# Heads scaled on GpSimd, the feed-forward bias as matmul rows, single output and value tiles, and new instruction orders in a decoder-layer kernel

## The chip, the cores and the metric

The kernel runs on one core of a Trainium2 chip. Its time is what one launch takes on the device, in microseconds (us). Five engines of the core take part: TensorE (PE in the profile, PEld its weight loads), VectorE (DVE), ScalarE (ACT), GpSimd (POOL) and SyncE (SP), which starts nearly all DMA transfers. Each engine works off its own list of instructions in order; semaphores tie the lists together.

## The reference

For each of 64 sequences of 256 tokens and 256 features, one pre-norm decoder layer in float32: causal self-attention with an ALiBi slope per head (16 heads of 16 features), cross-attention to 120 context rows, and a feed-forward part of three matrix products and a tanh.

```python
def attn(x, ...):                      # q, k, v = x @ W.T + b, per head
    scores = einsum('bhqd,bhkd->bhqk', q, k) * scale + alibi_causal
    out = einsum('bhqk,bhkd->bhqd', softmax(scores), v)
    return einsum('bld,ed->ble', out, Wo) + bo
def xattn(q, ctx, ...):                # the same without bias or mask, over ctx
    ...
def ffn(x, weight, aux_weight1, aux_weight2, bias):
    h = x @ weight @ aux_weight1 @ aux_weight2
    return tanh(h + bias)
x = x + attn(layernorm(x), ...)
x = x + xattn(layernorm(x), ctx_1024, ...)
x = x + ffn(layernorm(x), ...)
```

## The kernel before

The unit of work is a sequence; one step handles one, and several sequences are in flight, each at another stage. What every engine does in step t, and in which order, is written in the table `ORDER`: an entry is (kind, offset, part) and means that the engine does this kind's part for sequence t + offset. `walk` unrolls the first and last steps and runs steps 6 to 61 as a hardware loop of two steps per turn. An engine's list has no other freedom: what waits holds up all behind it on that engine.

The stages of a sequence, by their names in the table:

- LN1, LN2, LN3: moments on DVE (`moments`, L969 and L973), the rest on POOL (`normalise`, L1125 to L1139); LN1_T and so on turn the result on PE (L530), and ACT and DVE split it in a high and a low float32r half.
- K, Q, XQ, V, OUT_PROJ, XOUT_PROJ, FFN: twelve 256-column matmuls each (L546, L560). Every second step also has CTX_T, XK for two sequences (L546); XV is done for each.
- Q_STACK, K_STACK, XQ_STACK: SP copies the halves into stacked tiles by DMA (L434). MAX (12 banks) and XMAX (8 banks): bf16 products on PE whose row maxima DVE reduces (L951, L959); MAX_T, XMAX_T turn the maxima, ACT copies them to `neg_rows` (L826), and a DMA puts them in the stacks (L442).
- SCORE (16 heads) and XSCORE (8 pairs): products on PE, exponentials on ACT (L789, L798).
- ATTEND and XATTEND, parts 0 and 1, on PE: probabilities times values, eight heads each, in the one `attend` bank of PSUM. On DVE, `heads` has four parts: 0 and 1 turn a bank into `turned` (L995), 2 takes the reciprocal of the row sums (L1004) and multiplies the heads by it into `normed` (L1006), 3 turns back (L1011). ACT then makes the high half (OUT_T or XOUT_T, L805) and POOL the low half (L1158); OUT_PROJ or XOUT_PROJ multiply them.
- `residual1` and `residual2` (L1047, L1053) add the residual on DVE; POOL has put the projections' biases on the residual before (X_BIAS, RES_BIAS, L1150).
- FFN ends with the bias on DVE (`ffn_bias`, L1059), tanh on ACT (L832), the last sum on POOL (`finish`, L1164, into `res`) and STORE on SP. LOAD_X (L400) fetches the sequence two further on into the `x_in` buffer that `residual1` has just read.

PSUM banks go round in rings (`RINGS`: max 3, score 2, attend 1, misc 2); a bank is taken once the semaphore in `GIVEN_BACK` says that its last user is done.

## Time and profile before

| | |
|---|---|
| median of 3 runs | 2281.48 us (2278.8 to 2284.31) |
| profiled execution | 2281.68 us, of which the span is 2280.0 us |
| mean granted TensorE clock | 0.984 |
| PE, DVE, ACT, POOL busy | 90%, 80%, 55%, 38% of the span |

Busy shares are means over the whole span. PE's matmuls overlap and their ends are modelled, so 90% busy is not 90% of what PE could do. The granted clock stands in tenths of the full 2.4 GHz; in the loop it is 1.00. The views read below are the timeline of one engine (start, length, engine, line, names, in brackets the idle time before it and what ended it), the groups by line, the chain of work that ended last, and the DMA transfers with their time from issue to landing.

### The profile page before, as it was taken

What the parts mean: (1) busy time and instruction counts of PE and PEld (TensorE: products, weight loads), DVE (VectorE), ACT (ScalarE), POOL (GpSimd) and SP (SyncE); (2) the same over time, 40 slices, a digit from 0 to 9 for tenths busy, and PEclk for the clock granted to TensorE, in tenths of its full rate; (3) what the DMA queues carried; (4) which work ended last, traced back from release to release, by engine and by line L of the source; (5) the groups of instructions that cost most, each with busy time, mean ns of one, the idle gap of its engine ahead of it and who ended that gap; (6) DMA issues with size and microseconds to landing.
All of it is one profiled execution on the core that took longest, in us unless ns stands there. A gap on an engine that the chain in (4) does not pass through costs nothing.

```text
span 2280.0 us, 63391 instructions
## 1 busy us (share of the span) xinstructions
PE 2047.2 (90%) x20552; PEld 1708.4 (75%) x20552; DVE 1819.7 (80%) x3584; ACT 1242.6 (55%) x2682; POOL 874.4 (38%) x1500
## 2 busy tenths in 40 slices
...
GB/s 138 89 104 113 105 115 115 103 115 113 102 116 109 103 115 109 113 102 113 123 102 116 104 102 116 114 109 104 118 115 103 112 113 102 116 107 110 105 90 24
DMA packets 165321, 244.81 MB, mean 107 GB/s; under 512 B 20128, under 2 KB 88464, under 8 KB 162200
## 3 DMA queue, kind: packets, MB, share of 16 engines
...
q14 instruction: 18, 0.15, 0.0%
...
## 4 chain that ended last, share of the span: by engine, by line
PE 65%; POOL 10%; issue 9%; DVE 8%; ACT 4%; SPq 2%; DMA 2%; POOLq 1%; DVEq 0%; ACTq 0%
PE ps_misc L560 13%; PE ps_misc L546 12%; PE ps_attend L657 6%; PE ps_max L617 5%; PE ps_score L634 5%; PE ps_score L643 5%; PE ps_max L605 4%; PE ps_score L633 3%; POOL chain_t L1158 3%; PE ps_attend L675 3%; PE ps_attend L661 2%; DVE maxima_and_ident L951 2%; PE ps_misc L530 2%; POOL rstd_LN L1128 2%; PE ps_max L599 2%
## 5 line engine op out<-in xcount | busy, mean ns | idle before, releaser
L789 ACT ACTIVATE probs<-ps_score 128x384 f32<-128x384 f32 x1024 | 470.7, 493 | 279.3 <-PE ps_score L634 273.3
L951 DVE TENSOR_REDUCE maxima_and_ident<-ps_max 128x2 f32<-128x512 f32 (+1 forms) x768 | 480.6, 674 | 17.1 <-PE ps_max L605 13.0
L959 DVE TENSOR_REDUCE maxima_and_ident<-ps_max 128x4 f32<-128x480 f32 x512 | 316.0, 649 | 35.5 <-PE ps_max L617 32.9
L633 PE MATMUL ps_score<-q_stack,k_stack 128*128 128x128 f32 x1024 | 282.1, 276 | 66.8 <-ACT probs L789 59.4
L798 ACT ACTIVATE probs<-ps_score 120x512 f32<-120x512 f32 x512 | 293.4, 594 | 55.8 <-PE ps_score L643 43.9
L634 PE MATMUL ps_score<-q_stack,k_stack 128*128 128x256 f32 x1024 | 314.0, 335 | 0.0
L1164 POOL TENSOR_TENSOR res<-res,chain_n 128x512 f32<-128x512 f32 x64 | 82.0, 1281 | 580.9 <-ACT chain_n L832 580.9
L633 PEld LDWEIGHTS ps_score<-q_stack,k_stack 128*128 128x128 f32 x1024 | 195.5, 191 | 131.0 <-ACT probs L789 82.5
L643 PE MATMUL ps_score<-xq_stack,xk_stack 128*120 128x256 f32 x1024 | 231.7, 319 | 33.6 <-ACT probs L798 19.6
L1125 POOL TENSOR_SCALAR ve<-mv_LN 128x2 f32<-128x2 f32 x192 | 36.7, 191 | 538.3 <-DVE mv_LN L973 515.3
L1158 POOL TENSOR_TENSOR chain_t<-turned,chain_t 128x512 fp32r<-128x512 f32 x128 | 163.3, 1276 | 138.9 <-ACT chain_t L805 138.9
L643 PEld LDWEIGHTS ps_score<-xq_stack,xk_stack 128*120 128x120 f32 x1024 | 146.5, 185 | 85.5 <-ACT probs L798 55.7
L995 DVE STREAM_TRANSPOSE turned<-ps_attend 128x512 f32<-128x512 f32 x256 | 181.8, 710 | 27.5 <-PE ps_attend L661 17.5
L634 PEld LDWEIGHTS ps_score<-q_stack,k_stack 128*128 128x128 f32 x1024 | 196.3, 192 | 0.0
L605 PE MATMUL ps_max<-k_stack,q_stack 127*128 127x256 bf16 x1024 | 184.5, 281 | 7.0 <-DVE maxima_and_ident L951 7.0
L617 PE MATMUL ps_max<-xk_stack,xq_stack 127*128 127x120 bf16 x2048 | 167.7, 218 | 4.4 <-DMA xq_stack<-q_nat 2.7
L925 DVE TENSOR_TENSOR chain_t<-ps_misc,chain_t 128x512 fp32r<-128x512 f32 x128 | 88.5, 691 | 94.3 <-ACT chain_t L772 94.3
L657 PE MATMUL ps_attend<-probs,v_aug 128*32 128x256 f32 x2048 | 162.3, 384 | 1.1 <-ACT probs L789 1.1
L1139 POOL TENSOR_SCALAR chain_n<-res,rstd_LN,nmr_LN 128x256 f32<-128x256 f32 x256 | 140.3, 555 | 31.7 <-POOL nmr_LN L1134 31.7
L1128 POOL TENSOR_TENSOR rstd_LN<-ve,half 128x2 f32<-128x2 f32 x192 | 135.0, 703 | 16.0
L675 PE MATMUL ps_attend<-probs,xv_aug 120*32 120x256 f32 x2048 | 138.6, 388 | 1.0 <-ACT probs L798 1.0
L826 ACT ACTIVATE neg_rows<-ps_misc 32x128 fp32r<-32x128 f32 x128 | 34.3, 268 | 185.7 <-PE ps_misc L625 185.6
...
## 6 DMA issues: line engine op xcount, KB each, us to landing
k_stack<-k_nat SPq DMA_DIRECT2D x192, 256.0 KB, 3.8
q_stack<-q_nat SPq DMA_DIRECT2D x192, 256.0 KB, 5.0
xq_stack<-q_nat SPq DMA_DIRECT2D x192, 256.0 KB, 3.7
xk_stack<-scr_xk SPq DMA_DIRECT2D x192, 128.0 KB, 3.0
x_in<-in_x SPq DMA_DIRECT2D x64, 256.0 KB, 2.7
...
out_y<-res SPq DMA_DIRECT2D x64, 256.0 KB, 2.2
...
```

The lines of the kernel that those rows point to most:

```text
L546: mm = pe.matmul(bk[:, m, :], wt[w][:, k, m * P:(m + 1) * P], src_t(h, k), start=(k == 0 and n == 0), stop=(k == NB - 1 and n == 2))
L560: mm = pe.matmul(bk[:, m, :], src_t(h, k)[:, m * P:(m + 1) * P], wt[w][:, k, :], start=(k == 0 and n == 0), stop=(k == NB - 1 and n == 2))
L605: mm = pe.matmul(two[:, j, :], narrow(qs[0:SHIFT, h, P:T]), narrow(ks[0:SHIFT, h, :]), start=True, stop=True)
L617: mm = pe.matmul(bk[:, j * C:(j + 1) * C], narrow(xq_stack[0:SHIFT, h, qb * P:(qb + 1) * P]), narrow(xk_stack[0:SHIFT, b % 2, h, 0:C]), st ...
L633: pe.matmul(bk[:, P:T], ks[:, h, P:T], qs[:, h, P:T], start=True, stop=True)
L634: pe.matmul(bk[:, T:2 * T], ks[:, h, 0:P], qs[:, h, :], start=True, stop=True)\
L643: mm = pe.matmul(bk[0:C, j * T:(j + 1) * T], xk_stack[:, b % 2, h, 0:C], xq_stack[:, h, :], start=True, stop=True)
L657: pe.matmul(bk[32 * j:32 * j + 32, at:at + T], v_aug[b % 2][:, 0, h * VW:h * VW + 32], probs[:, h, P:3 * P], start=True, stop=False, skip_ ...
L789: act.activation(probs[:, h, :], bank_of("SCORE", i, b, h)[:, P:4 * P], ACT.Exp)\
L798: act.activation(probs[0:C, 2 * u:2 * u + 2, 0:T], blocks(bank_of("XSCORE", i, b, u))[0:C], ACT.Exp).then_inc(sem("xprobs_ready"), 1)
L951: dve.tensor_reduce(o, ins, AX.X, ALU.max, negate=True).then_inc(sem("max_taken"), 1)
L959: dve.tensor_reduce(neg_max["x"][:, 4 * g:4 * g + 4, qb], bk, AX.X, ALU.max, negate=True).then_inc(sem("xmax_taken"), 1)
```

## The change

- DVE's normalisation becomes two pieces: DVE takes the reciprocal into a new tile `shares`, and POOL does the multiplication (`scale`, kinds ATTEND and XATTEND in POOL's list). The turn back waits for POOL.
- The feed-forward bias is split in two float32r rows (a high and a low part) once at the start, and each of FFN's two blocks ends with one more matmul of two rows of ones by these rows. The DVE addition goes, and tanh reads PSUM.
- The finished sequence gets a tile of its own, `out_n`, which STORE reads; `residual1` therefore no longer waits for a store. The values `v_aug` are one tile instead of two. Small LayerNorm columns share one tile.
- The orders of all five engines are new. On SP, LOAD_X now stands ahead of XK_SAVE, and MAX_STACK ahead of XK_STACK. On PE, MAX 0 to 2 stand ahead of FFN, MAX 8 ahead of OUT_PROJ, XATTEND 0 behind MAX_T, and seven SCORE heads instead of six ahead of XOUT_PROJ.

```diff
     "SP": (
-        ("LOAD_CTX", 0, 0), ("XK_STACK", -1, 0), ("MAX_STACK", 0, 0), ("XQ_STACK", -1, 0),
+        ("LOAD_CTX", 0, 0), ("MAX_STACK", 0, 0), ("XK_STACK", -1, 0), ("XQ_STACK", -1, 0),
...
     "POOL": (
-        ("RES_BIAS", -2, 0), ("LN3", -2, 0), ("FFN", -2, 0), ("OUT_T", 0, 0), ("LN2", 0, 0),
-        ("X_BIAS", 1, 0), ("LN1", 2, 0), ("XOUT_T", -1, 0),
+        ("FFN", -2, 0), ("LN2", 0, 0), ("LN1", 2, 0), ("XATTEND", -1, 0), ("RES_BIAS", -1, 0),
+        ("XOUT_T", -1, 0), ("LN3", -1, 0), ("ATTEND", 1, 0), ("X_BIAS", 2, 0), ("OUT_T", 1, 0),
     ),
...
-    "FFN": ("ffn_taken", 1), "XV": ("xv_taken", 1),
+    "FFN": ("tanh_done", 1), "XV": ("xv_taken", 1),
...
-        v_aug = [sb(f"v_aug{p}", [P, NB, H * VW + HD]) for p in range(2)]
+        v_aug = sb("v_aug", [P, NB, H * VW + HD])
+        out_n = sb("out_n", [P, NB, D])
...
+        ffn_rows = sb("ffn_rows", [66, D], F32R)
...
+        ffn_ones = neg_rows[64:66, :].bitcast(F32R)
...
+        shares = sb("shares", [P, 32])
...
-                sp.dma_start(out[seq(i, b)].rearrange("(a p) d -> p a d", p=P), res[b % 2][:, :, :])\
-                    .then_inc(sem(f"stored{b % 2}"), 16)
+                sp.dma_start(out[seq(i, b)].rearrange("(a p) d -> p a d", p=P), out_n[:, :, :])\
+                    .then_inc(sem("stored"), 16)
...
-                                               stop=(k == NB - 1 and n == 2))
+                                               stop=(k == NB - 1 and n == 2 and kind != "FFN"))
+                        if kind == "FFN":
+                            mm = pe.matmul(bk[:, m, :], ffn_ones, ffn_rows[64:66, :], start=False, stop=True)
...
-                wait(act, "attended", 2, i, b - 1)
+                wait(act, "attended", 2, i, b)
...
-                wait(act, "ffn_taken", 1, i, b, 1)
-                act.activation(chain_n[:, :, :], chain_n[:, :, :], ACT.Tanh).then_inc(sem("tanh_done"), 1)
+                wait(act, "FFN_pe", 1, i, b, 1)
+                act.activation(chain_n[:, :, :], blocks(bank_of("FFN", i, b)), ACT.Tanh)\
+                    .then_inc(sem("tanh_done"), 1)
...
-                    dve.reciprocal(share, pairs[:, :, HD:HD + 1]).then_inc(sem(f"{name}_rsum"), 1)
-                    wait(dve, f"{name}_rsum", 1, i, b, 1)
-                    dve.tensor_tensor(scaled, pairs[:, :, 0:HD], share.to_broadcast([P, 32, HD]), ALU.mult)\
                         .then_inc(sem(taken), 1)
+                def share(i, b):
+                    wait(dve, taken, 2, i, b, 2)
+                    dve.reciprocal(shares[:, :].unsqueeze(2), pairs[:, :, HD:HD + 1])\
+                        .then_inc(sem(f"{name}_shares"), 1)
...
-                v = 16 * (b // 2)
-                if not isinstance(i, int) or v > 0:
-                    dve.wait_ge(sem(f"stored{b % 2}"), v if isinstance(i, int) else 16 * i + v)
+                wait(dve, "out_ready", 1, i, b - 1)
...
-            def ffn_bias(i, b, _):
-                wait(dve, "FFN_pe", 1, i, b, 1)
-                bk = blocks(bank_of("FFN", i, b))
-                dve.tensor_tensor(chain_n[:, :, :], bk,
-                                  bo["ffn"][:, :].unsqueeze(1).to_broadcast([P, NB, D]), ALU.add)\
-                    .then_inc(sem("ffn_taken"), 1)
...
+            def scale(name):
+                pairs = turned[:, :, :, :, :].rearrange("p u c e w -> p (u c e) w")
+                scaled = normed[:, :, :, :, :].rearrange("p u c e w -> p (u c e) w")
+
+                def f(i, b, _):
+                    wait(pool, f"{name}_shares", 1, i, b, 1)
...
+                    pool.tensor_tensor(scaled, pairs[:, :, 0:HD],
+                                       shares[:, :].unsqueeze(2).to_broadcast([P, 32, HD]), ALU.mult)\
+                        .then_inc(sem(f"{name}_scaled"), 1)
+                return f
...
-                pool.tensor_tensor(res[b % 2][:, :, :], res[b % 2][:, :, :], chain_n[:, :, :], ALU.add)\
+                wait(pool, "stored", 16, i, b)
+                pool.tensor_tensor(out_n[:, :, :], res[b % 2][:, :, :], chain_n[:, :, :], ALU.add)\
                     .then_inc(sem("out_ready"), 1)
```

What stands on DVE behind ATTEND's second half (a step without XK), before: turn, reciprocal, product, feed-forward bias, turn back, and then the reductions of MAX 0 to 7 and the residual.

```order
L995 STREAM_TRANSPOSE turned<-ps_attend 128x2x8x32
L1004 RECIPROCAL ps_attend<-turned 128x32
L1006 TENSOR_TENSOR normed<-turned,ps_attend 128x512
L1059 TENSOR_TENSOR chain_n<-ps_misc,bias_ffn 128x512
L1011 STREAM_TRANSPOSE turned<-normed 128x512
L951 TENSOR_REDUCE maxima_and_ident<-ps_max 128x4
L951 TENSOR_REDUCE maxima_and_ident<-ps_max 128x2 x2
```

The same place now:

```order
L1021 STREAM_TRANSPOSE turned<-ps_attend 128x2x8x32
L1027 RECIPROCAL shares<-turned 128x32
L978 TENSOR_REDUCE maxima_and_ident<-ps_max 128x4
L978 TENSOR_REDUCE maxima_and_ident<-ps_max 128x2 x2
L1032 STREAM_TRANSPOSE turned<-normed 128x512
L978 TENSOR_REDUCE maxima_and_ident<-ps_max 128x4
```

The product and the bias are gone from DVE, and three reductions stand between the reciprocal and the turn back.

DVE towards the end of the MAX reductions, before: the last three reductions, XATTEND's first turn, the moments of LN1, the low half of LN2_T, and XATTEND's second turn.

```order
L951 TENSOR_REDUCE maxima_and_ident<-ps_max 128x4
L951 TENSOR_REDUCE maxima_and_ident<-ps_max 128x2 x2
L995 STREAM_TRANSPOSE turned<-ps_attend 128x2x8x32
L969 BN_STATS st_LN<-x_in 128x6 x2
L973 BN_AGGR mv_LN<-st_LN 128x2 x2
L925 TENSOR_TENSOR chain_t<-ps_misc,chain_t 128x512
L995 STREAM_TRANSPOSE turned<-ps_attend 128x2x8x32
```

And now:

```order
L978 TENSOR_REDUCE maxima_and_ident<-ps_max 128x4
L978 TENSOR_REDUCE maxima_and_ident<-ps_max 128x2 x2
L996 BN_STATS cols<-x_in 128x6 x2
L1000 BN_AGGR cols<-cols 128x2 x2
L1021 STREAM_TRANSPOSE turned<-ps_attend 128x2x8x32
L952 TENSOR_TENSOR chain_t<-ps_misc,chain_t 128x512
L1021 STREAM_TRANSPOSE turned<-ps_attend 128x2x8x32
```

The moments of LN1 now stand ahead of XATTEND's first turn.

POOL from the end of LN2 to the low half that XOUT_PROJ needs, before (`x_in` with `bias_o` is X_BIAS, `chain_t` the low half):

```order
L1139 TENSOR_SCALAR chain_n<-res,rstd_LN,nmr_LN 128x256
L1150 TENSOR_TENSOR x_in<-x_in,bias_o 128x512 [waits LN1_done]
L1125 TENSOR_SCALAR ve<-mv_LN 128x2 [waits LN1_moments]
L1128 TENSOR_TENSOR rstd_LN<-ve,half 128x2 [waits LN1_small]
L1130 TENSOR_TENSOR mr<-mv_LN,rstd_LN 128x2 [waits LN1_small]
L1134 TENSOR_SCALAR nmr_LN<-mr 128x2 [waits LN1_small]
L1139 TENSOR_SCALAR self_n<-x_in,rstd_LN,nmr_LN 128x256 [waits LN1_small,LN1_T_pe]
L1139 TENSOR_SCALAR self_n<-x_in,rstd_LN,nmr_LN 128x256
L1158 TENSOR_TENSOR chain_t<-turned,chain_t 128x512 [waits XOUT_T_hi]
```

And now:

```order
L1150 TENSOR_SCALAR chain_n<-res,cols 128x256
L1136 TENSOR_SCALAR cols<-cols 128x2 [waits LN1_moments]
L1139 TENSOR_TENSOR cols<-cols 128x2 [waits LN1_small]
L1141 TENSOR_TENSOR cols<-cols 128x2 [waits LN1_small]
L1145 TENSOR_SCALAR cols<-cols 128x2 [waits LN1_small]
L1150 TENSOR_SCALAR self_n<-x_in,cols 128x256 [waits LN1_small,LN1_T_pe]
L1150 TENSOR_SCALAR self_n<-x_in,cols 128x256
L1181 TENSOR_TENSOR normed<-turned,shares 128x512 [waits XOUT_T_shares]
L1161 TENSOR_TENSOR res<-res,bias_xo 128x512 [waits LN2_done]
L1169 TENSOR_TENSOR chain_t<-turned,chain_t 128x512 [waits XOUT_T_hi]
```

X_BIAS has left this place; the scaling of XATTEND's heads and RES_BIAS have come in behind LN1.

## Rows read from the trace of the kernel before

**Rows 1.** The page: busy time, share of span and instructions of each engine.
```profile
PE 2047.2 (90%) x20552; PEld 1708.4 (75%) x20552; DVE 1819.7 (80%) x3584; ACT 1242.6 (55%) x2682; POOL 874.4 (38%) x1500
```

**Rows 2.** The page: chain of work that ended last, by engine.
```profile
PE 65%; POOL 10%; issue 9%; DVE 8%; ACT 4%; SPq 2%; DMA 2%; POOLq 1%; DVEq 0%; ACTq 0%
```

**Rows 3.** One line's instructions (L1047): duration min/median/max in ns, first to last start.
```profile
L1047 DVE TENSOR_TENSOR res<-ps_misc,x_in x64: 680/691/692, 105.9 to 2220.7; 128x512 f32<-128x512 f32 x64
```

**Rows 4.** Timeline of DVE, one step: start, us, engine, line, names.
```profile
1005.23 0.72 DVE L995 STREAM_TRANSPOSE turned<-ps_attend 128x512 f32<-128x512 f32 x1 [0.20 <-PE ps_attend L661]
...
1006.37 0.69 DVE L1006 TENSOR_TENSOR normed<-turned,ps_attend 128x512 f32<-128x512 f32 x1
1006.98 0.68 DVE L1059 TENSOR_TENSOR chain_n<-ps_misc,bias_ffn 128x512 f32<-128x512 f32 x1
1007.58 0.70 DVE L1011 STREAM_TRANSPOSE turned<-normed 128x512 f32<-128x512 f32 x1
1008.20 4.83 DVE L951 TENSOR_REDUCE maxima_and_ident<-ps_max 128x4 f32<-128x512 f32 x8
1013.16 0.69 DVE L1047 TENSOR_TENSOR res<-ps_misc,x_in 128x512 f32<-128x512 f32 x1
...
1017.50 0.70 DVE L995 STREAM_TRANSPOSE turned<-ps_attend 128x512 f32<-128x512 f32 x1
1018.13 0.71 DVE L969 BATCH_NORM_STATS2 st_LN<-x_in 128x6 f32<-128x256 f32 x2
```

**Rows 5.** Timeline of PE, two steps.
```profile
1003.66 0.64 PE L657 MATMUL ps_attend<-probs,v_aug 128*32 128x256 f32 x8
...
1018.86 0.66 PE L530 MATMUL ps_misc<-maxima_and_ident,chain_n 128*128 128x128 f32 x4 [0.60 <-ACT v_aug L811]
1019.44 1.07 PE L675 MATMUL ps_attend<-probs,xv_aug 120*32 120x256 f32 x16
...
1024.71 0.33 PE L633 MATMUL ps_score<-q_stack,k_stack 128*128 128x128 f32 x1 [1.00 <-ACT probs L789]
...
1025.69 0.38 PE L560 MATMUL ps_misc<-w_xo_hi,chain_t 128*128 128x256 f32 x1
...
1031.90 0.28 PE L546 MATMUL ps_misc<-self_t,w_q_lo 128*128 128x256 f32 x1
...
1040.21 0.40 PE L599 MATMUL ps_max<-k_stack,q_stack 127*128 127x128 bf16 x4
...
1053.76 1.07 PE L675 MATMUL ps_attend<-probs,xv_aug 120*32 120x256 f32 x16
...
1059.79 0.39 PE L560 MATMUL ps_misc<-w_xo_hi,chain_t 128*128 128x256 f32 x1
...
1070.81 0.64 PE L657 MATMUL ps_attend<-probs,v_aug 128*32 128x256 f32 x8
```

**Rows 6.** Chain in order of time: one FFN, twelve matmuls.
```profile
1038.94 1.43 PE ps_misc L560 x12
```

**Rows 7.** Timeline of POOL, one step.
```profile
1009.64 1.28 POOL L1158 TENSOR_TENSOR chain_t<-turned,chain_t 128x512 fp32r<-128x512 f32 x1
...
1017.59 1.09 POOL L1139 TENSOR_SCALAR chain_n<-res,rstd_LN,nmr_LN 128x256 f32<-128x256 f32 x2 [0.24 <-POOL nmr_LN L1134]
1018.65 1.27 POOL L1150 TENSOR_TENSOR x_in<-x_in,bias_o 128x512 f32<-128x512 f32 x1
...
1024.36 1.27 POOL L1158 TENSOR_TENSOR chain_t<-turned,chain_t 128x512 fp32r<-128x512 f32 x1 [1.38 <-ACT chain_t L805]
```

**Rows 8.** POOL by line: L1158's durations, and the power of two elements.
```profile
L1158 POOL TENSOR_TENSOR chain_t<-turned,chain_t x128: 1261/1275/1294, 97.6 to 2259.7; 128x512 fp32r<-128x512 f32 x128
L1128 POOL TENSOR_TENSOR rstd_LN<-ve,half 128x2 f32<-128x2 f32 x192 | 135.0, 703 | 16.0
```

**Rows 9.** DMA: time to landing of `x_in`, and the issues into `q_stack`.
```profile
DMA to landing us min/median/max: 2.6/2.7/5.7
q_stack<-q_nat SPq DMA_DIRECT2D x192, 256.0 KB, 5.0
```

More of the change, by code:

```diff
@@ L80 @@
[L80 to L84 removed]
+        ("SCORE", 0, 12), ("SCORE", 0, 13), ("XMAX", -1, 4), ("XMAX", -1, 5), ("SCORE", 0, 14),
```

127 lines of the change are left out of this document (71 added, 56 removed).

## The prediction

> **What bounds the kernel now.** I read the page's busy shares first. PE is busy 90% of the span, DVE 80%, ACT 55%, POOL 38% [rows 1]: no engine is full, so the time is set by how the lists of the engines meet. The chain of work that ended last says the same: PE holds 65% of it, POOL 10%, issue 9%, DVE 8% [rows 2]. `residual1` comes once per sequence, first at 105.9 and last at 2220.7 us [rows 3]: 2114.8 / 63 = 33.57 us per step, and two steps from ATTEND's second half to the same place take 1070.81 - 1003.66 = 67.15 [rows 5]. A saving per step therefore counts about 62 times.
>
> The timelines of PE and DVE then show two stretches per step. The first runs from ATTEND's second half (1003.66) to the end of XATTEND's second half (1019.44 + 1.07 = 1020.51), 16.85 us [rows 5]. In it DVE works nearly without a gap: turn, reciprocal, product, feed-forward bias, turn back from 1005.23 to 1008.20, eight reductions to 1013.03, `residual1` at 1013.16, later XATTEND's first turn at 1017.50 and LN1's moments at 1018.13 [rows 4]. PE runs ahead and waits for what comes back; at its end LN2_T stood idle 0.60 [rows 5]. I take DVE's row of work and the LayerNorm on POOL behind it as what sets the length of this stretch.
>
> The second stretch, from there to the next ATTEND, belongs to PE, with two holes ahead of XOUT_PROJ: 1.00 us for ACT's exponentials, and the wait for the low half, which POOL made from 1024.36 to 1025.63 [rows 5, 7]. From XATTEND's end to XOUT_PROJ it is 1025.69 - 1020.51 = 5.18 us, in the second step 1059.79 - 1054.83 = 4.96 [rows 5].
>
> **First stretch.** The product takes 1006.98 - 1006.37 = 0.61 us of DVE and the feed-forward bias 1007.58 - 1006.98 = 0.60 [rows 4]. Both leave. DVE goes from the reciprocal to MAX 0 at 1006.37 instead of 1008.20, and the turn back (1008.20 - 1007.58 = 0.62) stands three reductions later, so that MAX 3 and all behind it come 1.21 earlier. The turn back itself must not wait for POOL: three reductions of 4.83 / 8 = 0.60 cover 1.81, the scaling needs 1.28. Then the other edges. OUT_PROJ needs its low half: turn back from 1006.37 + 1.81 = 1008.18 to 1008.80, ACT's copy and POOL's row to about 1010.9, as before (1009.64 + 1.28 = 1010.92 [rows 7]). OUT_PROJ takes 1.43 [rows 6], so it ends at about 1012.4; DVE wants its result after nine reductions, at 1006.37 + 0.62 + 9 x 0.60 = 1012.4. LN2's result, ready on POOL at 1017.59 + 1.09 = 1018.68 [rows 7], comes at 1017.47 by the same shift. LN1's moments move ahead of XATTEND's first turn, and the turn (0.63) behind them, still ends where the two ended before less 1.21. XATTEND's second half can start at about 1019.44 - 1.2. I take 1.1 us per step. The extra work of PE here is two matmuls of 256 columns in FFN: no row shows one of two rows, so between 0 and the 1.43 / 12 = 0.12 of a full one [rows 6]; I take 0.12, 0.24 per step, beside PE's waits. Without that cover it costs 0.24 x 62 = 15 us.
>
> **Second stretch.** The product of XATTEND's heads moves from DVE (0.69 [rows 4]) to POOL. No row shows it there. The nearest is POOL's two-input row of the same size, 1275 ns, 1261 to 1294 over 128 instructions [rows 8]; I take 1.28. Bounds: 0.69 as on DVE, and 1.28 + 0.70 = 1.98, if its strided and repeated operands cost as much on top as the power of two elements does [rows 8]. It lies on the path from XATTEND to XOUT_PROJ: turn, reciprocal, POOL, turn back, ACT, POOL. Against DVE's 0.61 it adds 0.67 and two handoffs of some 0.1 less what is hidden: about 0.8. ACT already came some 0.3 late to this row in the first step (it was at XQ's high half) and hardly in the second, so the path grows by 0.5 to 0.75. PE does one score head more ahead of XOUT_PROJ, 384 columns at 1.43 / 12 / 256 each, 0.18. Net loss 0.3 and 0.55: I take 0.45 per step. POOL has X_BIAS (1018.65 to 1019.92 [rows 7]) out of LN1's way, so LN1 is done as the shares arrive; RES_BIAS behind the scaling fits beside the turn back and ACT's copy, also about 1.3 together.
>
> **Edits with no price.** Storing from `out_n`, one tile of values and the bank given back by tanh only change waits that are long over: V's copy stands a whole stretch behind the ATTEND that it now waits for. On SP, XK_SAVE behind LOAD_X and XK_STACK behind MAX_STACK each let one short queue of issues pass; their readers come in the next stretch. Start and end: three tiny DVE operations at the start, the longer hop and the saved bias at the end; 2 us in all.
>
> **New tight places.** LN1 stands earlier behind `residual1`, and LOAD_X, which fetches its input, goes only when `residual1` is done. Before, 1018.13 - 1013.16 - 0.69 = 4.28 us lay between them [rows 4]. Now MAX 8 (0.60) and XATTEND's turn (0.63) are gone from between: 3.05. The load lands 2.7 after issue, 2.6 to 5.7 [rows 9], plus a handoff of 0.2 like the one in [rows 4]: it fits by 0.15. And MAX 0 stands ahead of FFN: from Q's last matmul to MAX 0 there were 1040.21 - 1032.18 = 8.03 us [rows 5] for halves, issue and a landing of 5.0 [rows 9]. FFN's 1.43 leaves, two score heads and two XMAX banks (1728 columns, 0.80) come in: 7.4. PE's wait for this is new, 0 to 0.63; FFN, tanh and the rest of MAX are queued behind it. I take 0.3, hidden, because DVE comes to MAX 0 only 1.1 us after ATTEND.
>
> **The sum.** 1.1 - 0.45 = 0.65 per step, 62 steps: 40 us. 2281.68 - 40 + 2 = 2244 us. The profiled execution is 0.2 us above the median 2281.48, so nothing is corrected.
>
> **Rivals.**
> The second stretch loses nothing. ACT now has an exponential ahead of the copy that waits for POOL, and PE's 1.00 hole is there to be filled. Then 1.1 x 62 = 68: 2216 us. Against it: the path itself is longer than the hole's end.
>
> The first stretch is given back at `q_stack`. If PE, not DVE, is the later one at MAX 0, the full 0.63 counts: 0.65 - 0.63 = 0.02 per step, 2282 us: no change. For it: DMA landings there were just in time before. Against: DVE's 1.1 us.
>
> Slower: `x_in`. STORE used to go some 4 us ahead of LOAD_X (POOL was done with the last sum by 1009.64 [rows 7], `residual1` ended at 1013.85); now POOL does the low half first, and the sum ends at about 1012.2, so 256 KB go out as 256 KB come in. With a landing of 4.0 LN1 is 1.15 late, DVE stands, and XATTEND's second half with it: 1.1 - 1.15 - 0.45 = -0.5, 31 + 2 us more, 2315; with 5.0, the row of the crowded `q_stack` [rows 9], 2377. It decides from a landing of 3.5 us on.
>
> Slower: the offload blocks DVE. The Trainium skill, "Perfetto Trace Analysis", section "Optimizing Scalar/DVE Operations", warns that the two engines share a read port of SBUF, so that moving operations from one to the other might not help. As a mechanism here: DVE stands for the 1.28 of the first scaling, where MAX 0 and 1 are due. 1.1 - 1.28 - 0.45 = -0.63: 39 + 2 more, 2323 us. Against it: POOL's row at 1009.64 lies under eight reductions that go at 0.60 each [rows 4, 7], and its 128 lengths differ by 33 ns [rows 8].
>
> **Chances and range.** The forecast, 2225 to 2265 us: 0.52. Second stretch free: 0.15. `q_stack`: 0.17, half of it within 0.2%. `x_in`: 0.11. Blocked DVE: 0.05. What a measurement of this kernel can tell from no change is about 0.2%, 4.6 us. So faster 0.52 + 0.15 + 0.09 = 0.76, same 0.08, slower 0.16. The scaling's bounds move the sum by -0.59 x 62 = -37 and +0.70 x 62 = +43: 2207 to 2287. I take 2208 to 2290, which leaves out most of the slower cases and a tip of the fast one.
>
> **What would show it.** Right: DVE's reciprocal followed by a reduction at once, two steps in about 65.9 us, the first stretch near 15.7 and XATTEND to XOUT_PROJ near 5.7; scaling near 1.28 on POOL. Wrong: DVE idle ahead of LN1's statistics, released by the load of `x_in`; PE idle ahead of MAX 0 by more than 0.6, released by `q_stack`; reductions longer than 0.60 beside the scaling; a scaling far from 1.28. If `residual1` waits for OUT_PROJ instead of DVE, the first stretch was PE's or POOL's, and the 1.1 falls.

## The result: 1.2% slower

The changed kernel took 2306.82 us (median; 2306.57 to 2311.81), the kernel before 2280.57 in the same session (2278.80 to 2284.31). The ratio is 1.0116, with a 95% interval of 1.0103 to 1.0129. The prediction was 2244 us.

Shares of the engines and chain of the changed kernel, from its page; its mean granted clock is 0.967, where it was 0.984. The lines answer to [rows 1] and [rows 2]:

```profile
PE 2120.0 (92%) x20680; PEld 1762.8 (76%) x20680; DVE 1713.4 (74%) x3396; ACT 1202.4 (52%) x2683; POOL 1009.0 (44%) x1627
...
PE 62%; DMA 15%; ACT 6%; issue 4%; SPq 4%; POOL 4%; DVE 4%; ACTq 0%; POOLq 0%; DVEq 0%
```

The work moved as the change says: DVE is 106 us lighter, POOL 135 us heavier. But PE is 73 us busier, and only 128 matmuls were added. In the chain DVE's share fell from 8% to 4%, and DMA rose from 2% to 15%. So the chain now follows PE and the transfer into `q_stack`, which invites the conclusion that this transfer is the loss. Runs 5 and 8 speak against it: run 5 still has that wait and is faster than both kernels, and run 8 fills it and gains nothing.

Next `residual1` (L1065 now) by line, to be held against [rows 3], and the scaling on POOL:

```profile
L1065 DVE TENSOR_TENSOR res<-ps_misc,x_in x64: 676/687/693, 107.8 to 2242.3; 128x512 f32<-128x512 f32 x64
...
L1181 POOL TENSOR_TENSOR normed<-turned,shares x128: 1054/1059/1063, 98.2 to 2281.5; 128x512 f32<-128x512 f32 x128
```

The mean step is (2242.3 - 107.8) / 63 = 33.88 us, 0.31 more than before. The mean hides that the steps fall into two groups. The context's work comes in every second step, so the steps alternate: before, 32.91 and 34.22 us throughout. In the changed kernel they are 32.86 and 34.08, a pair of 66.94, slightly shorter than the 67.13 of before. But 17 of the 54 steps from the eighth on take some 1.5 us more (35.56 in place of 34.08, 34.33 in place of 32.86), 26.0 us in all. The balance: 31 pairs at -0.19 are -6, the long steps +26, a later start +1.9 and a longer tail +3.2 (from the last `residual1` to the end 62.5 us, before 59.3). That is 25; the span grew by 24.8.

So there are two questions. Why is an undisturbed pair only 0.19 us shorter, where 1.3 were forecast, and what are the long steps?

**The undisturbed step.** PE's timeline from MAX 0 through FFN (columns as in [rows 5]):

```profile
1016.51 0.40 PE L611 MATMUL ps_max<-k_stack,q_stack 127*128 127x128 bf16 x4 [0.60 <-DMA q_stack<-q_nat]
...
1017.12 0.37 PE L570 MATMUL ps_misc<-w_ffn_hi,chain_t 128*128 128x256 f32 x1
...
1017.81 0.28 PE L570 MATMUL ps_misc<-w_ffn_hi,chain_t 128*128 128x256 f32 x1
1018.01 0.38 PE L574 MATMUL ps_misc<-ffn_rows,neg_rows 2*128 2x256 f32 x1
1018.32 0.39 PE L570 MATMUL ps_misc<-w_ffn_hi,chain_t 128*128 128x256 f32 x1
1018.55 0.28 PE L570 MATMUL ps_misc<-w_ffn_lo,chain_t 128*128 128x256 f32 x1
...
1019.54 0.41 PE L611 MATMUL ps_max<-k_stack,q_stack 127*128 127x128 bf16 x4
```

FFN goes from 1017.12 to the start of MAX 3 at 1019.54: 2.42 us. Counted in the same way, from its first matmul to MAX 0 at 1040.21 [rows 5], it took 1.51 before (the chain's 1.43 of [rows 6] counts from the end of the matmul ahead of FFN to the end of FFN's last):

```profile
1038.70 0.36 PE L560 MATMUL ps_misc<-w_ffn_hi,chain_t 128*128 128x256 f32 x1
```

So FFN is 0.9 us longer. Around the two-row matmul, from 1017.81 to 1018.32, 0.51 us pass; two ordinary matmuls would take 0.24. DVE in the same stretch, to be held against [rows 4]:

```profile
1016.46 0.35 DVE L1027 RECIPROCAL shares<-turned 128x32 f32<-128x32 f32 x1
1016.95 1.89 DVE L978 TENSOR_REDUCE maxima_and_ident<-ps_max 128x4 f32<-128x512 f32 x3
1018.76 0.70 DVE L1032 STREAM_TRANSPOSE turned<-normed 128x512 f32<-128x512 f32 x1
1019.99 3.68 DVE L978 TENSOR_REDUCE maxima_and_ident<-ps_max 128x4 f32<-128x512 f32 x6 [0.53 <-PE ps_max L611]
1023.92 0.69 DVE L1065 TENSOR_TENSOR res<-ps_misc,x_in 128x512 f32<-128x512 f32 x1 [0.25 <-PE ps_misc L570]
```

A reduction follows the reciprocal at once, as predicted. But the row has two waits that the step read before does not have, 0.53 us at MAX 3, which stands behind FFN, and 0.25 at `residual1`. The first stretch, by PE:

```profile
1014.14 0.64 PE L669 MATMUL ps_attend<-probs,v_aug 128*32 128x256 f32 x8
...
1029.84 1.07 PE L687 MATMUL ps_attend<-probs,xv_aug 120*32 120x256 f32 x16
```

That is 1029.84 + 1.07 - 1014.14 = 16.77 us, where it was 16.85 and was to be 15.7.

**The long steps.** Windows of one of them, from the thin stretch ahead of XOUT_PROJ on. The columns are the window, its length, the busy time and number of instructions of PE, weight load, DVE, ACT and POOL, then the granted clock (1.00 is 2.4 GHz, 0.50 is 1.2 GHz), DMA share and GB/s:

```profile
1100.50:1102.50 2.00, 1.11 (x7) 0.71 (x6) 1.30 (x3) 2.00 (x7) 1.62 (x2) 1.00 0.06 16
...
1103.50:1106.70 3.20, 3.20 (x17) 3.20 (x16) 0.95 (x2) 0.29 (x1) 0.00 (x0) 0.50 0.63 150
```

PE is thinly busy from 1100.5 to 1102.5 (1.11 of 2.0 us), while ACT works without a gap: the scores ahead of XOUT_PROJ wait for its exponentials. Behind that the clock stands at half in the 3.2 us shown, through XOUT_PROJ and half of K. At half clock these do 1.6 us of work, so 1.6 are lost; the step is 1.5 longer. In the kernel before no window of 10 us between 200 and 2200 us shows a granted clock below 1.00; in the changed one 20 do.

The thin stretch alone does not decide it. These are the 4 us ahead of XOUT_PROJ in this long step, in a step of the same kind that kept its clock, and in the kernel before:

```profile
1099.20:1103.20 4.00, 3.01 (x22) 2.34 (x20) 1.65 (x4) 3.22 (x9) 3.56 (x3) 1.00 0.20 46
1032.26:1036.26 4.00, 3.02 (x22) 2.35 (x20) 1.63 (x4) 3.22 (x9) 3.56 (x3) 1.00 0.20 45
1021.69:1025.69 4.00, 2.90 (x23) 2.38 (x21) 2.48 (x5) 2.92 (x8) 2.42 (x4) 1.00 0.11 22
```

The first two are alike in every column, and only behind the first did the clock fall.

### The profile page after: what moved, and what is told of

The parts are those of the page before. It is cut to its first block, busy times and chain, and to the rows that moved or that the text cites. A ratio compares the mean times of both kernels' runs of the same rounds, so it can differ in the third digit from the quotient of the medians.

```text
span 2304.8 us, 63400 instructions
## 1 busy us (share of the span) xinstructions
PE 2120.0 (92%) x20680; PEld 1762.8 (76%) x20680; DVE 1713.4 (74%) x3396; ACT 1202.4 (52%) x2683; POOL 1009.0 (44%) x1627
## 4 chain that ended last, share of the span: by engine, by line
PE 62%; DMA 15%; ACT 6%; issue 4%; SPq 4%; POOL 4%; DVE 4%; ACTq 0%; POOLq 0%; DVEq 0%
PE ps_misc L570 18%; PE ps_misc L553 14%; DMA q_stack<-q_nat 13%; PE ps_attend L687 6%; PE ps_max L617 5%; PE ps_score L655 5%; ACT q_nat L794 4%; PE ps_max L611 4%; POOL chain_t L1169 4%; SPq L442 3%; PE ps_score L646 2%; DVE turned L1021 2%; PE ps_misc L583 2%; ACT chain_t L819 2%; PE ps_misc L574 2%
## 5 line engine op out<-in xcount | busy, mean ns | idle before, releaser
L1181 POOL TENSOR_TENSOR normed<-turned,shares 128x512 f32<-128x512 f32 x128 | 135.6, 1059 | 501.5 <-DVE shares L1027 499.6
L1136 POOL TENSOR_SCALAR cols<-cols 128x2 f32<-128x2 f32 x192 | 36.7, 191 | 511.1 <-DVE cols L1000 487.1
L655 PE MATMUL ps_score<-xq_stack,xk_stack 128*120 128x256 f32 x1024 | 199.9, 298 | 2.7 <-ACT probs L812 1.9
L617 PE MATMUL ps_max<-k_stack,q_stack 127*128 127x256 bf16 x1024 | 172.9, 280 | 0.4 <-DVE maxima_and_ident L978 0.4
L794 ACT ACTIVATE k_nat<-ps_misc,bias_k 128x256 fp32r<-128x256 f32 x128 | 53.7, 470 | 203.5 <-PE ps_misc L553 203.5
L1150 POOL TENSOR_SCALAR chain_n<-res,cols 128x256 f32<-128x256 f32 x256 | 140.2, 555 | 30.7 <-POOL cols L1145 30.7
L1032 DVE STREAM_TRANSPOSE turned<-normed 128x512 f32<-128x512 f32 x128 | 90.4, 706 | 76.7 <-POOL normed L1181 76.7
L846 ACT ACTIVATE chain_n<-ps_misc 128x512 f32<-128x512 f32 x64 | 38.2, 597 | 206.9 <-PE ps_misc L574 206.9
```

The costliest lines, as they stand in the source:

```text
L617: mm = pe.matmul(two[:, j, :], narrow(qs[0:SHIFT, h, P:T]), narrow(ks[0:SHIFT, h, :]), start=True, stop=True)
L655: mm = pe.matmul(bk[0:C, j * T:(j + 1) * T], xk_stack[:, b % 2, h, 0:C], xq_stack[:, h, :], start=True, stop=True)
```

## Theories and experiments

Theory "rows": the two-row matmul costs far more than its 0.12 us, on PE's path, and DVE waits for it. Theory "clock": the long steps come of PE's idle time in the thin stretch. Rival "landing": MAX 0 ahead of FFN exposes the transfer into `q_stack`, and this bounds the step. The prediction's own steps are tested with them: DVE's row sets the first stretch; the scaling on POOL costs the second stretch.

In the edits below, lines of `ORDER` are shortened to the entries that matter. All twelve runs, each held against the kernel before of its own session. A pair is two steps without long ones, from `residual1`'s starts (the sum of the lower quartiles of either kind of step); long steps are those over 1 us above it, of 54.

| kernel | median us | ratio, 95% interval | pair us | long steps |
|---|---|---|---|---|
| before | 2278.5 to 2281.9 | 1 | 67.12 | 0 |
| changed | 2306.8 | 1.0116 [1.0103, 1.0129] | 66.93 | 17 |
| 1 changed, full bias rows | 2274.5 | 0.9970 [0.9952, 0.9988] | 65.70 | 20 |
| 2 changed, fillers | 2274.3 | 0.9972 [0.9961, 0.9984] | 66.90 | 0 |
| 3 before, two-row bias | 2305.9 | 1.0113 [1.0090, 1.0136] | 67.89 | 0 |
| 4 before, full bias rows | 2270.6 | 0.9969 [0.9955, 0.9983] | 66.99 | 0 |
| 5 full rows and fillers | 2237.1 | 0.9811 [0.9794, 0.9829] | 65.68 | 0 |
| 6 new orders, fillers, bias on DVE | 2275.6 | 0.9970 [0.9958, 0.9981] | 66.83 | 0 |
| 7 changed, FFN ahead of MAX 0 | 2342.6 | 1.0281 [1.0256, 1.0305] | 68.66 | 13 |
| 8 as 5, FFN in halves | 2234.6 | 0.9799 [0.9783, 0.9816] | 65.70 | 0 |
| 9 as 5, Q sooner on ACT | 2248.4 | 0.9866 [0.9850, 0.9883] | 66.12 | 0 |
| 10 as 1, XATTEND's product on DVE | 2307.8 | 1.0129 [1.0112, 1.0146] | 66.6, see there | 28 |
| 11 as 5, the same with RES_BIAS late | 2237.5 | 0.9808 [0.9792, 0.9824] | 65.68 | 0 |
| 12 8 and 11 together | 2237.2 | 0.9809 [0.9793, 0.9826] | 65.71 | 0 |

### 1: the bias rows over all 128 rows

```diff
-        ffn_rows = sb("ffn_rows", [66, D], F32R)
+        ffn_rows = sb("ffn_rows", [P, D], F32R)
+        ffn_ones = sb("ffn_ones", [P, P], F32R)
...
-   mm = pe.matmul(bk[:, m, :], ffn_ones, ffn_rows[64:66, :], start=False, stop=True)
+   mm = pe.matmul(bk[:, m, :], ffn_ones[:, :], ffn_rows[:, :], start=False, stop=True)
```

> The changed kernel, with the two bias matmuls of each FFN over all 128 rows (a tile of ones, 126 rows of the bias tile zero) in place of rows 64 and 65 alone; the arithmetic is the same. Theory 'rows' (a matmul that uses two of the array's rows between full ones costs about 0.5 us on TensorE's path, where the prediction had 0.12): FFN goes from 2.42 to about 1.67 us, and as TensorE sets the first stretch the step gets up to 0.75 shorter, 46 us over 62 steps: about 2260. Rival 'landing' (MAX 0 behind q_stack sets the first stretch, whatever stands behind it): FFN is shorter but the time stays within 8 us of 2307. Rival 'clock' (the loss is the half-clock stretches): the time falls by less than 46 and the drops stay, about 17 of them.

It took 2274.5 us, and a pair 65.70 in place of 66.93: 0.61 a step. Some 20 steps stay long, as the expectation "clock" has it, so both losses stand side by side. What DVE waited for the MAX banks fell by 32 us, of the 38 that 62 steps gain. DVE's wait between 200 and 2200 us (total us, times, longest), in the changed kernel and then in this run:

```profile
DVE maxima_and_ident L978 <- PE ps_max L611: 46.6, 96, 0.6
```

```profile
DVE maxima_and_ident L980 <- PE ps_max L611: 14.7, 33, 0.7
```

PE's timeline of FFN in this run:

```profile
1001.98 0.37 PE L570 MATMUL ps_misc<-w_ffn_hi,chain_t 128*128 128x256 f32 x1
...
1002.67 0.28 PE L570 MATMUL ps_misc<-w_ffn_hi,chain_t 128*128 128x256 f32 x1
1002.79 0.28 PE L574 MATMUL ps_misc<-ffn_rows,ffn_ones 128*128 128x256 f32 x1
1002.91 0.28 PE L570 MATMUL ps_misc<-w_ffn_hi,chain_t 128*128 128x256 f32 x1
...
1003.75 0.41 PE L611 MATMUL ps_max<-k_stack,q_stack 127*128 127x128 bf16 x4
```

FFN takes 1003.75 - 1001.98 = 1.77 us, and the bias matmul goes at the pitch of the others, 0.12. The same sum over 64 times as many rows is 0.65 us an FFN cheaper, and the two full matmuls cost 0.25 over the 1.52 of twelve, which is the prediction's 0.24. The weight loads show where the time goes. First those of the changed kernel, then those of this run (PEld; the columns are those of the timeline):

```profile
1017.69 0.19 PEld L570 LDWEIGHTS ps_misc<-w_ffn_hi,chain_t 128*128 128x128 f32 x1
1018.01 0.18 PEld L574 LDWEIGHTS ps_misc<-ffn_rows,neg_rows 2*128 2x128 f32 x1
1018.32 0.19 PEld L570 LDWEIGHTS ps_misc<-w_ffn_hi,chain_t 128*128 128x128 f32 x1
```

```profile
1002.55 0.19 PEld L570 LDWEIGHTS ps_misc<-w_ffn_hi,chain_t 128*128 128x128 f32 x1
1002.67 0.19 PEld L574 LDWEIGHTS ps_misc<-ffn_rows,ffn_ones 128*128 128x128 f32 x1
1002.79 0.19 PEld L570 LDWEIGHTS ps_misc<-w_ffn_hi,chain_t 128*128 128x128 f32 x1
```

Run 1 also changes where the rows lie (two rows at partitions 64 and 65 became all 128) and gives the ones a tile of their own. Whether it is the number of rows or their place that costs, no run shows.

### 2: fillers in the thin stretch

```diff
+            def fill(i, b, n):
+                for _ in range(n):
+                    pe.matmul(blocks(banks["max"][0])[:, 0, :], w_hi["ffn"][:, 0, 0:P], w_hi["ffn"][:, 0, :],
+                              start=True, stop=True)
...
-        ("SCORE", 1, 3), ("SCORE", 1, 4), ("SCORE", 1, 5), ("SCORE", 1, 6), ("XOUT_PROJ", -1, 0),
+        ("SCORE", 1, 3), ("FILL", 1, 4), ("SCORE", 1, 4), ("FILL", 1, 4), ("SCORE", 1, 5), ("SCORE", 1, 6),
+        ("FILL", 1, 2), ("XOUT_PROJ", -1, 0),
```

> The changed kernel with ten more matmuls a step (4, 4 and 2, of 128 x 256 into a bank of the row maxima that is free there, never read) between SCORE 3, 4, 5 and ahead of XOUT_PROJ, where TensorE waits for ScalarE's exponentials; the result is unchanged. Theory 'clock' (the granted clock falls to half right behind this thin stretch in about 17 of 62 steps, at some 1.48 us each): the half-clock stretches between 200 and 2200 us go to nearly none and the time falls by up to 25 us, to 2282 to 2290. Rival (the clock falls for another reason, or the fillers displace real work): as many drops as before, and a time of 2307 or more.

The long steps are gone, the pair stays at 66.90, and the time falls by 32.5 us to 2274.3, more than the 25 expected. No window of 10 us between 200 and 2200 us has a clock below 1.00. Ten matmuls a step whose result nobody reads make the kernel faster. So PE's idle time in this stretch is needed for the drop: filled, it does not come. It is not enough: why the clock fell in one step of three, and never in the kernel before, whose stretch ahead of XOUT_PROJ has a hole of 1.00 us [rows 5], is open.

### 3 and 4: the bias rows in the old orders

The kernel before, with nothing changed but the bias: two rows in run 3, 128 rows in run 4, where the small columns also lie in one tile for want of room.

```diff
-        ("FFN", -2, 0), ("ATTEND", 0, 3), ("MAX", 1, 0), ("MAX", 1, 1), ("MAX", 1, 2),
+        ("ATTEND", 0, 3), ("MAX", 1, 0), ("MAX", 1, 1), ("MAX", 1, 2),
...
+                        if kind == "FFN":
+                            mm = pe.matmul(bk[:, m, :], ffn_ones, ffn_rows[64:66, :], start=False, stop=True)
```

> The kernel before with the feed-forward's bias as two rows on TensorE and VectorE's bias entry left out, all orders otherwise as they were. The prediction's step (VectorE's row sets the first stretch; 0.60 gained, 0.24 paid beside TensorE's waits): 0.4 to 0.6 a step faster, 2243 to 2256. Theory 'rows' (0.99 a step on TensorE's path, which sets this stretch as much as VectorE's): 0 to 0.4 a step slower, 2281 to 2305.

Run 3 took 2305.9 us, as theory "rows" expected (a little beyond its end): the two rows alone, in the old orders, cost 0.39 a step (67.89 against 67.12), although DVE is rid of 0.60.

> The kernel before with the feed-forward's bias as a matmul over all 128 rows, VectorE's bias entry left out, all orders as they were (the small columns lie together in one tile for want of room). The prediction's first step (VectorE's row sets the first stretch, and 0.60 off it is worth 0.5): 0.35 to 0.5 a step faster, 2250 to 2259. Rival (TensorE sets it as much as VectorE: 0.24 more on TensorE's path, nothing gained): no change or up to 0.15 a step slower, 2278 to 2290.

Run 4 took 2270.6, between the two expectations. The pair is only 0.13 shorter, 4 us in 31 pairs; the rest is outside the steps (`residual1` starts first at 95.9, not 105.9). So in the old orders 0.60 us off DVE, with 0.25 more on PE, is worth 0.07 a step. The first stretch got 0.38 shorter in steps without the context's work and 0.25 longer in those with it (16.87 to 16.49 and 17.64 to 17.89): FFN stands ahead of MAX 0 there, and in the latter PE's two more matmuls cost their full length. Full rows against two: 0.45 a step.

### 5: both together

> The changed kernel with both of the single edits: the bias matmuls over all 128 rows, and the ten filler matmuls a step. If the two losses stand side by side (the rows 1.19 us a pair of steps on TensorE's path, the drops of the clock 1.49 us each), a pair of steps takes 65.75 us throughout, and the time is about 2240 (2280.4 less 31 pairs of 1.38 us, and 1 to 4 more at the ends). Rival (one covers the other: a step that is shorter by the rows comes to the fillers sooner, and the wait for q_stack grows by as much): 2255 to 2274.

The two edits above in one kernel: 2237.1 us, ratio 0.9811, 3 us under the 2240 of the first expectation. Neither loss covers the other, and this version beats both kernels.

### 6: what the bias is worth off DVE, in the new orders

```diff
-        ("ATTEND", 0, 3), ("MAX", 1, 3), ("MAX", 1, 4),
+        ("ATTEND", 0, 3), ("FFN", -2, 0), ("MAX", 1, 3), ("MAX", 1, 4),
```

The bias tile, `ffn_bias` and the tanh in place come back with it, and the bias matmuls go.

> The changed kernel's orders with fillers, and the feed-forward's bias back on VectorE (its entry of 0.60 us behind ATTEND's turn back), no bias rows on TensorE. To be held against full rows and fillers (2237.1 us). The prediction's step (VectorE's row sets the first stretch, so 0.60 on it costs most of itself): 0.35 to 0.6 a step slower, 2259 to 2274. Rival (TensorE sets it, and loses 0.24 of bias matmuls): 0 to 0.24 a step faster, 2222 to 2237.

2275.6 us: 38.5 more than run 5, a little beyond the first expectation; a pair 1.15 longer, 0.58 a step. The prediction's first step holds in the new orders: 0.60 on DVE's row costs 0.58, though PE has two matmuls less. PE now waits for DVE's reductions, 26.7 us between 200 and 2200 us where it was 0.4 in run 5. Held against before, run 6 also prices the rest of the change (product off DVE, scaling on POOL, new orders, with fillers): (67.12 - 66.83) / 2 = 0.15 a step.

### 7, 8 and 9: is the landing of q_stack on the path?

Run 7 puts FFN back ahead of MAX 0, in the changed kernel:

```diff
-        ("XMAX_T", -1, 0), ("MAX", 1, 0), ("MAX", 1, 1), ("MAX", 1, 2), ("FFN", -2, 0), ("MAX", 1, 3),
+        ("XMAX_T", -1, 0), ("FFN", -2, 0), ("MAX", 1, 0), ("MAX", 1, 1), ("MAX", 1, 2), ("MAX", 1, 3),
```

> The changed kernel with FFN moved back ahead of MAX 0 to 2 in TensorE's order, the two-row bias matmuls kept. Theory 'landing' (TensorE waits 0.60 us a step at MAX 0 for q_stack's transfer, and TensorE sets this stretch): FFN fills the wait, the step gets up to 0.6 shorter, about 2270. Rival (the wait is covered: VectorE comes to MAX 0 late, as the prediction had it): no change, 2300 to 2310.

Neither came: 2342.6 us, a pair 1.73 longer than in the changed kernel. The wait for `q_stack` is gone, and DVE's timeline has another in its place:

```profile
1023.53 0.35 DVE L1027 RECIPROCAL shares<-turned 128x32 f32<-128x32 f32 x1
1025.59 1.89 DVE L978 TENSOR_REDUCE maxima_and_ident<-ps_max 128x4 f32<-128x512 f32 x3 [1.70 <-PE ps_max L611]
...
1028.02 3.64 DVE L978 TENSOR_REDUCE maxima_and_ident<-ps_max 128x4 f32<-128x512 f32 x6
```

DVE stands 1.70 us for MAX 0, and then works through without a gap. MAX 0 ahead of FFN is what lets DVE go on, and 0.6 us of wait on PE is cheap beside a whole FFN of 2.42.

Run 8 keeps that order and fills the wait with half of FFN, on top of run 5:

```diff
-        ("XMAX_T", -1, 0), ("MAX", 1, 0), ("MAX", 1, 1), ("MAX", 1, 2), ("FFN", -2, 0), ("MAX", 1, 3),
+        ("XMAX_T", -1, 0), ("FFN", -2, 0), ("MAX", 1, 0), ("MAX", 1, 1), ("MAX", 1, 2), ("FFN_B", -2, 0), ("MAX", 1, 3),
```

> The kernel with full bias rows and fillers (2237.1 us), with FFN in two halves on TensorE: the seven matmuls of the first half ahead of MAX 0, those of the second behind MAX 2 as now. Theory 'landing' (TensorE's wait of 0.27 to 0.60 us for q_stack at MAX 0 is on the path): the first half (0.84 us) fills the wait, all that stands behind MAX 2 comes 0.27 to 0.60 sooner, 0.3 to 0.45 a step, 2209 to 2219. Rival (VectorE's row binds from MAX 0 on, and gets MAX 0 by 0.24 to 0.57 later): 0 to 0.3 a step slower, 2237 to 2256.

PE's waits at MAX between 200 and 2200 us, in run 5 and then in run 8 (total us, times, longest; L613 in run 8 is L611):

```profile
PE ps_max L611 <- DMA q_stack<-q_nat: 26.4, 57, 1.7
```

```profile
PE ps_max L613 <- DVE maxima_and_ident L989: 16.5, 29, 0.8
...
PE ps_max L613 <- DMA q_stack<-q_nat: 0.5, 1, 0.5
```

The wait for `q_stack` falls from 26.4 to 0.5 us, and the pair is 65.70 in place of 65.68. The median is 2.5 us lower, within the intervals. PE now waits for DVE's reductions instead. So with full rows filling the wait is worth nothing, and "landing" falls there: DVE's row is as long beside it. (Half of FFN is 0.84 us and longer than the wait, so MAX 0 also comes a little later for DVE; this run does not part the two.) For the changed kernel itself no run settles it: there the wait of 0.60 us and the long FFN stand one behind the other ahead of MAX 3, for which DVE waits 0.53, so a sooner landing could have won some of that back. Run 7 does not tell, as it puts all of FFN ahead of MAX 0. The 13% of the span that the landing has in the chain of the changed kernel are true as a chain of releases; as a price they are not, since run 5 is 70 us faster with the wait still there.

Run 9 made `q_stack` itself sooner, on top of run 5:

```diff
-        ("SCORE", 0, 8), ("SCORE", 0, 9), ("Q", 1, 0), ("SCORE", 0, 10),
+        ("SCORE", 0, 8), ("Q", 1, 0), ("SCORE", 0, 9), ("SCORE", 0, 10),
```

> The kernel with full bias rows and fillers, with ScalarE's part of Q moved ahead of SCORE 9 (it waits there 0.74 us for the scores while Q's bank is full). Theory 'landing' (MAX 0 waits for q_stack's transfer, 0.60 us in a step without context work and 0.27 in one with, and this wait is on the path): q_stack lands about 0.7 sooner, the waits go, and a pair gets up to 0.87 us shorter, 27 us: 2213 to 2225. Rival (VectorE's row is next, 0.33 us behind, or the exponentials of SCORE 9 hold up ATTEND 0 by what Q gains): 0 to 10 us.

2248.4 us, slower than run 5: the wait fell from 26.4 to 5.7 us between 200 and 2200 us, and the pair grew by 0.44. The chain of run 9, in order of time (start, length, what), goes through ACT at this place:

```profile
1144.24 0.47 ACT q_nat L801
1144.70 0.39 ACT probs L810
1145.63 0.57 PE ps_attend L669 x8
```

An exponential, now behind Q's copy, holds up ATTEND 0.

### 10 and 11: the product back on DVE

```diff
                     dve.reciprocal(shares[:, :].unsqueeze(2), pairs[:, :, HD:HD + 1])\
                         .then_inc(sem(f"{name}_shares"), 1)
+                    if kind == "XATTEND":
+                        wait(dve, f"{name}_shares", 1, i, b, 1)
...
+                        dve.tensor_tensor(normed[:, :, :, :, :].rearrange("p u c e w -> p (u c e) w"),
+                                          pairs[:, :, 0:HD], shares[:, :].unsqueeze(2).to_broadcast([P, 32, HD]),
+                                          ALU.mult).then_inc(sem(f"{name}_scaled"), 1)
...
-        ("LN1", 2, 0), ("XATTEND", -1, 0), ("RES_BIAS", -1, 0),
+        ("LN1", 2, 0), ("RES_BIAS", -1, 0),
```

> The changed kernel with full bias rows (so beside the 2274.5 us of that run) and XATTEND's product back on VectorE behind its reciprocal, as before; ATTEND's stays on GpSimd, no fillers. The prediction's step (the scaling on GpSimd costs the second stretch about 0.45): XATTEND's end to XOUT_PROJ is 0.4 to 0.5 shorter, 25 to 30 us. Theory 'clock' adds that the hole ahead of XOUT_PROJ, which the hand-over made longer, is what brings the drops: with it shorter they go as well, up to 30 us more. Rival (the hole comes of the new order of TensorE, which has seven scores there): the drops stay, and VectorE's 0.61 us delays XQ: 2260 to 2275.

2307.8 us, 33 slower than run 1, which none of the three expected. Its steps without a long one are 32.8 and 33.8 us, a pair of 66.6, and 28 of 54 are long, by 39 us. From XATTEND's end to XOUT_PROJ the mean is 5.75 us, where run 1 has 5.32, and one row explains it; why more steps are long is not shown apart. DVE and POOL at XATTEND's product in run 10, then in run 11:

```profile
1126.82 1.28 POOL L1170 TENSOR_TENSOR res<-res,bias_xo 128x512 f32<-128x512 f32 x1
1126.87 1.78 DVE L1035 TENSOR_TENSOR normed<-turned,shares 128x512 f32<-128x512 f32 x1
```

```profile
1105.52 0.69 DVE L1041 TENSOR_TENSOR normed<-turned,shares 128x512 f32<-128x512 f32 x1
...
1108.25 1.29 POOL L1184 TENSOR_TENSOR chain_t<-turned,chain_t 128x512 fp32r<-128x512 f32 x1 [2.75 <-ACT chain_t L826]
1109.49 1.29 POOL L1176 TENSOR_TENSOR res<-res,bias_xo 128x512 f32<-128x512 f32 x1
```

In run 10 POOL's RES_BIAS starts 0.05 us ahead of the product and ends at 1128.10; the product ends at 1128.65, 0.55 later. Run 11 puts RES_BIAS behind XOUT_T on POOL (with fillers):

```diff
-        ("LN1", 2, 0), ("RES_BIAS", -1, 0), ("XOUT_T", -1, 0), ("LN3", -1, 0),
+        ("LN1", 2, 0), ("XOUT_T", -1, 0), ("RES_BIAS", -1, 0), ("LN3", -1, 0),
```

> The kernel with full bias rows and fillers (2237.1 us, a pair of steps in 65.7), with XATTEND's product back on VectorE, and GpSimd's RES_BIAS behind XOUT_T instead of ahead of it. In the run with the product on VectorE alone that product took 1.78 us, and ended 0.55 behind the end of RES_BIAS on GpSimd, which had started 0.05 ahead of it. Theory 'port' (a product of VectorE with both operands in SBUF and a product of GpSimd don't run at the same time; VectorE's begins when GpSimd's ends): with RES_BIAS out of the way the product takes 0.6 us, and the hand-over to GpSimd is saved: 0.4 to 0.5 a step, 2206 to 2214. Rival (VectorE's product takes 1.8 us with these operands by itself): 1.78 us again, 2255 to 2275.

The product takes 0.69 us again: 691 to 766 ns over its 64, where run 10 had 691 to 1845. So it had stood still while POOL worked. The Trainium skill, "SBUF — State Buffer", section "SBUF: two separate sides", describes this: a DVE operation with two inputs in SBUF and a GpSimd operation that reads SBUF share one pair of ports, and whichever comes first keeps it to its end. The trace agrees. Before, the product took its shares from PSUM [rows 4].

The time of run 11, 2237.5, and its pair, 65.68, are those of run 5. So the scaling costs the second stretch the same on POOL and on DVE. The turn back behind it and ACT's copy show why, in run 5 and then in run 11:

```profile
1137.34 0.71 DVE L1040 STREAM_TRANSPOSE turned<-normed 128x512 f32<-128x512 f32 x1 [1.18 <-POOL normed L1189]
1138.19 0.64 ACT L826 ACTIVATE chain_t<-turned 128x512 fp32r<-128x512 f32 x1
```

```profile
1106.24 0.71 DVE L1047 STREAM_TRANSPOSE turned<-normed 128x512 f32<-128x512 f32 x1
1107.53 0.64 ACT L826 ACTIVATE chain_t<-turned 128x512 fp32r<-128x512 f32 x1
```

In run 11 the heads are turned back at 1106.95, and ACT's copy starts 0.58 us later; in run 5 it is 0.14. Counted from the end of XATTEND the copy starts at the same time, 3.24 and 3.31 us: on ACT it stands behind the high half of XQ and an exponential, and these set it.

### 12: halves of FFN and the product on DVE

> XATTEND's product on VectorE with RES_BIAS late, and FFN in halves, both over full bias rows and fillers. If 'port' and 'landing' both hold, 0.7 to 0.95 a step faster than 2237.1: 2178 to 2194. If one holds alone: as the run of that one. If the two share a wait: less than the sum.

2237.2 us: neither brought a gain alone, and they bring none together.

## Why the prediction was wrong

**"I take 0.12, 0.24 per step, beside PE's waits": the term that was mis-sized most.** The two-row matmuls made FFN 0.9 us longer, not 0.24. The working took a full matmul as the upper bound of one of two rows. Run 1 shows that it is none: two rows cost 0.65 an FFN more than full rows, and this is worth 0.61 a step, 38 us. Nor was it beside PE's waits: FFN now stands between MAX 2 and MAX 3, and DVE waited 0.53 for MAX 3.

**No step allowed for the granted clock.** The prediction saw PE's hole ahead of XOUT_PROJ as time to be filled, not as something that slows what follows. Half clock behind it cost 26 us in the profiled execution, and run 2 gives 32 us back. In the profile of before nothing spoke of it: the clock never fell in the steady steps.

Together these are about 70 us: with full rows and fillers the change takes 2237.1 us (run 5), against 2244 forecast. That this is near is in part luck: the first stretch gained 0.38 a step less than forecast and the second lost 0.45 less, and the two nearly cancel. Term by term, with PE and DVE in one step of run 5:

```profile
1118.75 0.64 PE L669 MATMUL ps_attend<-probs,v_aug 128*32 128x256 f32 x8
1126.16 0.39 PE L570 MATMUL ps_misc<-w_o_hi,chain_t 128*128 128x256 f32 x1
1127.88 0.69 DVE L1073 TENSOR_TENSOR res<-ps_misc,x_in 128x512 f32<-128x512 f32 x1 [0.31 <-PE ps_misc L570]
1133.81 1.07 PE L687 MATMUL ps_attend<-probs,xv_aug 120*32 120x256 f32 x16 [0.15 <-DVE turned L1029]
1140.24 0.38 PE L570 MATMUL ps_misc<-w_xo_hi,chain_t 128*128 128x256 f32 x1
```

- First stretch, 1.1 a step: 0.72 came (mean over the steps from 300 to 2150 us: 17.25 before, 16.53 in run 5). In the step shown it lasts 1133.81 + 1.07 - 1118.75 = 16.13 us (16.85 before; 15.7 predicted). The bias off DVE gave 0.58 in the new orders (run 6). What the product off DVE gave was not measured alone: with the scaling, the orders and the fillers it is 0.15, where 0.61 was counted. `residual1` waits 0.31 for OUT_PROJ, and 31 of 64 do. The prediction had named this as the sign that the stretch is PE's or POOL's, and that the 1.1 falls. Its working let OUT_PROJ end, after 1.43, just as DVE wants it; from its first start to its last end it takes 1.69 us (1126.16 to 1127.85), which is most of the 0.31.
- Second stretch, a loss of 0.45: none came. From XATTEND's end to XOUT_PROJ the mean did grow, from 5.07 to 5.32 us (in the step read 1140.24 - 1134.88 = 5.36, not 5.7), but from there to the next ATTEND it fell from 11.26 to 11.01, as one score head now stands ahead of XOUT_PROJ. The scaling took 1.06 us, not 1.28, and its place does not matter to the step (run 11 against run 5). This is the rival "the second stretch loses nothing", and the exponential on ACT that it named is part of the cause.
- `q_stack`, a wait of 0 to 0.63, "hidden, because DVE comes to MAX 0 only 1.1 us after ATTEND": the wait is as sized, 0.60 in the step shown of the changed kernel, and with full rows filling it gains nothing (run 8). In the changed kernel it was not shown to be, as MAX 3 waits behind it and the long FFN. The rival that gave the gain back at MAX 0 itself did not come: DVE goes on from the reciprocal to MAX 0 with no idle time marked.
- `x_in`, the slower rival: it did not come. The load lands in 2.7 us as before, and LN1's statistics waited for it 8 times in 64, for 1.9 us in all.
- The offload that blocks DVE: not in the changed kernel, whose reductions stay at 0.60 each beside the scaling. The mechanism is real, as run 10 shows for a DVE operation with two operands in SBUF.

The range reached to 2290 and the slower cases held 0.16. Both were too narrow for a price that no row showed.
